# A graph layer's edge stage: query rows in two halves taken by turns, and VectorE's loop begun one product later

### Which function is being tuned?

```python
q = x_norm @ Wq.T + bq                      # one row of 256 for each node
k = x_norm @ Wk.T + bk
v = x_norm @ Wv.T + bv
dk = silu(edge_attr @ Wdk.T + bdk)          # one row of 256 for each edge
dv = silu(edge_attr @ Wdv.T + bdv)
attn = silu(sum(q[dst] * k[src] * dk, axis=1)) * cosine_cutoff(edge_weight)
agg = segment_sum(v[src] * dv * attn[:, None], dst)
out = layernorm(x + x + agg @ Wo.T + bo)
```

### What does the change do?

`q_win` gets a second half. SyncE and TensorE each keep two registers, the half in use now and the one before, and swap them once a visit. SyncE's load of a window waits for the products of the visit before the previous one (`prev2` instead of `prev`). TensorE's products read the half that the register names; in group 0, where TensorE still works on the last group of the visit before, it is the half of before. On VectorE the visit's first product, `gate_rows(0, 0)`, is moved: it runs once ahead of the loops and then at the end of every visit, behind `visit.step()`, so the branch back comes after it; the tail after the loops leaves out its own first one.

```diff
@@ -856,7 +856,7 @@
         low = sb("low", [P, 2, SPAN], F32R)
         idx = sb("idx", [P, BLOCK_TILES], I32)
         kv = sb("kv", [P, BLOCK_TILES, 2 * H], F32)
-        q_win = sb("q_win", [P, 2 * H], F32R)
+        q_win = sb("q_win", [P, 2, 2 * H], F32R)
         place = sb("place", [P, BLOCK_TILES], BF16)
         hot = sb("hot", [P, GROUPS, P, G], BF16)
         hot_t = sb("hot_t", [P, 2, G, P], F32R)
@@ -892,6 +892,11 @@
         def all_visits(eng):
             return eng.value_load(total[0:1, 0:1], min_val=BLOCKS, max_val=BLOCKS * -(-N // P))
 
+        def swap_windows(eng, now, before, spare):
+            eng.reg_mov(spare, now)
+            eng.reg_mov(now, before)
+            eng.reg_mov(before, spare)
+
         def window_row(eng, first, r):
             return nc.s_assert_within(first + r * P, 0, NP - P,
                                       skip_runtime_bounds_check_because="a window starts at or below the largest dst")
@@ -912,6 +917,9 @@
             def _(sp):
                 visit = Visits(sp, "sp_e", "prev prev2 now16 next16")
                 row_before, row_before2 = sp.alloc_register("sp_row_before"), sp.alloc_register("sp_row_before2")
+                window_now, window_before, window_spare = (sp.alloc_register(f"sp_window_{x}") for x in ("now", "before", "spare"))
+                sp.reg_mov(window_now, 0)
+                sp.reg_mov(window_before, 1)
                 sp.reg_mov(row_before, 0)
                 sp.reg_mov(row_before2, 0)
 
@@ -956,11 +964,13 @@
                         load_attr(2, t)
                         load_attr(3, t)
                         sp.wait_ge(go, 1)
-                        sp.wait_ge(q_done[GROUPS - 1][1], visit.prev)
-                        sp.dma_start(q_win[:].bitcast(F32), q_tab[bass.ds(window_row(sp, node, r), P), :]).then_inc(q_landed, 16)
+                        sp.wait_ge(q_done[GROUPS - 1][1], visit.prev2)
+                        half = sp.snap(window_now, min_val=0, max_val=1)
+                        sp.dma_start(q_win[:, bass.ds(half, 1), :].rearrange("p a h -> p (a h)").bitcast(F32), q_tab[bass.ds(window_row(sp, node, r), P), :]).then_inc(q_landed, 16)
                         store_sums(visit.prev2, row_before2)
                         load_idx(1, t)
                         load_prior(row_before)
+                        swap_windows(sp, window_now, window_before, window_spare)
                         sp.reg_mov(row_before2, row_before)
                         sp.reg_mov(row_before, window_row(sp, node, r))
                         visit.step()
@@ -1002,6 +1012,10 @@
             @block.tensor
             def _(pe):
                 visit = Visits(pe, "pe_e", "cur prev prev2 now16")
+
+                window_now, window_before, window_spare = (pe.alloc_register(f"pe_window_{x}") for x in ("now", "before", "spare"))
+                pe.reg_mov(window_now, 0)
+                pe.reg_mov(window_before, 1)
                 preset(pe, turned, 0)
                 for p in range(2):
                     preset(pe, [s[p] for s in gate_done], 1)
@@ -1044,9 +1058,11 @@
                         if s == 0:
                             pe.wait_ge(q_landed, visit.now16)
                     pe.wait_ge(dotted[slot(c, 2)][p], of(c, 2))
+                    window = pe.snap(window_now if c else window_before, min_val=0, max_val=1)
+                    high_q, low_q = (q_win[:, bass.ds(window, 1), part].rearrange("p a h -> p (a h)") for part in (slice(0, H), slice(H, 2 * H)))
                     for k in (2 * p, 2 * p + 1):
-                        nc.tensor.matmul(q_ps[:, k, :], hot_t[:, s % 2, k, :], q_win[:, 0:H], start=True, stop=False)
-                        last = nc.tensor.matmul(q_ps[:, k, :], hot_t[:, s % 2, k, :], q_win[:, H:2 * H], start=False, stop=True)
+                        nc.tensor.matmul(q_ps[:, k, :], hot_t[:, s % 2, k, :], high_q, start=True, stop=False)
+                        last = nc.tensor.matmul(q_ps[:, k, :], hot_t[:, s % 2, k, :], low_q, start=False, stop=True)
                     last.then_inc(q_done[s][p], 1)
 
                 pe.wait_ge(dve_ready, 1)
@@ -1064,6 +1080,7 @@
                             of = visit.of_last
                         gather_q(c, 0, of)
                         gather_q(c, 1, of)
+                    swap_windows(pe, window_now, window_before, window_spare)
                 for c in range(GROUPS):
                     for p in range(2):
                         segment_sum(c, p)
@@ -1200,15 +1217,18 @@
 
                 dve.wait_ge(dve_ready, 1)
                 dve.wait_ge(pool_ready, 1)
+                gate_rows(0, 0)
                 with dve.Fori(0, BLOCKS) as t:
                     n = visits(dve, t)
                     with dve.Fori(0, n) as r:
                         for c in range(GROUPS):
-                            gate_rows(c, 0)
-                            if c == 0:
+                            if c:
+                                gate_rows(c, 0)
+                            else:
                                 dve.wait_ge(hot_ready[GROUPS - 1], visit.prev)
                                 nc.vector.tensor_scalar(place[:], dst_f[:, bass.ds(t * BLOCK_TILES, BLOCK_TILES)], window_f[:, bass.ds(t, 1)],
                                                         steps[:, bass.ds(r, 1)], ALU.subtract, ALU.subtract).then_inc(place_ready, 1)
+                            if c == 0:
                                 dot_rows(c, 0)
                                 one_hot(c)
                             else:
@@ -1224,8 +1244,9 @@
                                 dve.wait_ge(attn_ready[GROUPS - 1], visit.prev)
                                 nc.vector.tensor_copy(cut_now[:], cut[:, bass.ds(t * BLOCK_TILES, BLOCK_TILES)]).then_inc(cut_ready, 1)
                         visit.step()
+                        gate_rows(0, 0)
                 for c in range(GROUPS - 1):
-                    if c < 2:
+                    if c == 1:
                         gate_rows(c, 0)
                     attend(c)
                     if c < 2:
```

### Where does the old version spend its time?

The page is one execution under the profiler, slowest core; times in us unless marked ns, Lnnn a source line. Parts: engine busy times, 40 slices in busy tenths (PEclk is TensorE's granted clock), DMA queues, the critical chain, the costliest instruction groups (busy, mean ns, idle before and its releaser), DMA issues. The chain is left out here.

```text
span 2646.3 us, 53452 instructions
## 1 busy us (share of the span) xinstructions
PE 2305.6 (87%) x12356; PEld 1867.7 (71%) x12356; DVE 2258.3 (85%) x6414; ACT 1883.5 (71%) x4004; POOL 1730.2 (65%) x1828
## 2 busy tenths in 40 slices
PE   5436586999999999999999999999999999999975
PEld 4323344777878788777777778787777778777864
DVE  4267566999999999999999999999999999999965
ACT  1224434787888888788878888888887888888844
POOL 3344304777777777777777777777777777777723
PEclk8768788999999999999999999999999999999987
DMA  9646636999999999999999999999999999999943
GB/s 302 186 72 154 188 119 182 275 273 271 271 278 279 276 273 278 274 275 275 279 272 275 269 281 278 276 281 275 276 276 266 280 277 277 273 273 276 285 150 115
DMA packets 318259, 662.33 MB, mean 250 GB/s; under 512 B 79334, under 2 KB 131666, under 8 KB 318224
## 3 DMA queue, kind: packets, MB, share of 16 engines
q0 software_dynamic: 137824, 446.91, 57.9%
q1 hardware_dynamic: 172272, 205.20, 26.3%
q10 hardware_dynamic: 8128, 9.90, 1.2%
HBM read 602.50 MB, written 59.30 MB: 250 GB/s over the span
## 5 line engine op out<-in xcount | busy, mean ns | idle before, releaser
L979 POOL DMA_INDIRECT e_kv<-kv_tab,e_idx x1604 | 1569.9, 979 | 544.9 <-issue 480.6
L1097 ACT ACTIVATE e_gate_ps<-e_gate_ps 128x1024 f32<-128x1024 f32 x802 | 810.0, 1010 | 379.7 <-PE e_gate_ps L1030 379.7
L1159 DVE TENSOR_TENSOR e_gated<-e_kv,e_gate_ps 128x1024 f32<-128x1024 f32 x804 | 974.8, 1212 | 98.6 <-DMA e_kv<-kv_tab,e_idx 64.3
L1017 PE MATMUL e_sum_ps<-e_gated,e_weighed_hot 128*128 128x256 f32 x3232 | 829.8, 379 | 26.2 <-issue 24.0
L1029 PE MATMUL e_gate_ps<-wd_hi_lo,e_high 128*128 128x512 f32 x1604 | 729.4, 455 | 44.1 <-DVE e_gated L1159 42.0
L1017 PEld LDWEIGHTS e_sum_ps<-e_gated,e_weighed_hot 128*128 128x128 f32 x3232 | 582.2, 189 | 106.7 <-issue 24.8
L1169 DVE CUSTOM_DVE_ANT_0 e_gated<-e_gated,e_q_ps 128x256 f32<-128x256 f32 x1608 | 604.0, 410 | 44.7 <-PE e_q_ps L1049 43.8
L1030 PE MATMUL e_gate_ps<-wd_bias,e_low 128*128 128x512 f32 x1604 | 632.8, 395 | 0.0
L1107 ACT ACTIVATE e_weighed_hot<-e_hot,e_attn 128x128 f32<-128x128 bf16 x1612 | 525.7, 398 | 14.1 <-DVE e_attn L1179 5.0
L1048 PE MATMUL e_q_ps<-e_q_win,e_hot_t 128*128 128x256 f32 x1604 | 405.7, 286 | 54.6 <-issue 54.0
L1029 PEld LDWEIGHTS e_gate_ps<-wd_hi_lo,e_high 128*128 128x128 f32 x1604 | 302.0, 188 | 151.1 <-issue 88.8
(11 more groups left out here) (143 smaller groups left out, 1468.7 us busy)
## 6 DMA issues: line engine op xcount, KB each, us to landing
e_attr<-attr_groups_dram SPq DMA_DIRECT2D x800, 128.0 KB
e_kv<-kv_tab,e_idx POOLq DMA_INDIRECT x1604
e_q_win<-q_tab SPq DMA_DIRECT2D x100, 256.0 KB
sum_tab<-e_sums SPq DMA_DIRECT2D x102, 128.0 KB
e_prior<-sum_tab SPq DMA_DIRECT2D x101, 128.0 KB
q_tab<-l_q_out SPq DMA_DIRECT2D x50, 256.0 KB, 5.8
kv_tab<-l_kv_out SPq DMA_DIRECT2D x50, 256.0 KB, 6.4
xt_tab<-xt_out SPq DMA_DIRECT2D x50, 132.0 KB, 3.5
```

What stands on the lines that cost most here:

```text
L979: pool.indirect_dma_start(kv[:, k, :], None, kv_tab, bass.IndirectOffsetOnAxis(ap=idx[:, k:k + 1], axis=0)).then_inc(kv_landed[k // G][k % ...
L1017: last = nc.tensor.matmul(sum_ps[:, 0:H], weighed_hot[:, c % 2, k, :], gated[:, c * G + k, H:2 * H], start=(c == 0 and k == 0), stop=(c == ...
L1097: nc.scalar.activation(gate_ps[:, 2 * p:2 * p + 2, :], gate_ps[:, 2 * p:2 * p + 2, :], ACT.Silu).then_inc(silu_ready[s][p], 1)
L1159: nc.vector.tensor_tensor(gated[:, pair(s, p), :], kv[:, pair(s, p), :], gate_ps[:, 2 * p:2 * p + 2, :], ALU.mult).then_inc(gated_ready[s] ...
```

### How long did it take before?

| what | value |
|---|---|
| median of three runs | 2660.86 us |
| profiled execution, its own time | 2648.06 us |
| its span in the profile | 2646.3 us |
| mean granted TensorE clock | 0.956 |
| busy share of the span: PE, DVE, ACT, POOL | 87%, 85%, 71%, 65% |
| in the stretch 1200 to 1600 us: PE, DVE, ACT, POOL busy of 400 us | 380.85, 371.59, 324.18, 297.06 us |
| DMA share and granted clock in that stretch | 0.94 and 1.00 |

### What happened to the run time?

Change in run time: -1.3%.

The kernel after takes 2627.12 us (median of eight runs, 2618.57 to 2632.26) against 2661.14 us for the kernel before (eight runs, 2655.33 to 2666.36): a ratio of 0.9872, 95% interval 0.9855 to 0.9888, so 34 us less. The two traces are therefore only 19 us apart, and they show where idle time went better than how much of it.

A forecast was written before the change was run, and what follows sets the result against it. GpSimd's gathers with the issue between them, 2050 of 2097 us, were taken as the floor. Stalls of 44 + 34 = 78 us, capped at 47 us, less 10 us for registers, gave 35 us net: 2626 us, range 2590 to 2672.

The forecast's parts named there:

- With two halves the window's load will be issued early and TensorE's stall ends, 44 us.: Ahead of TensorE's products with query rows: 54.6 us idle, seen again as VectorE's 43.8 us, counted as about 44 us.
- The turned loop frees at most 34 us.: VectorE's branch ahead of a visit's first product, to be hidden behind that product: at most 34 of 98.6 us idle.
- The gathers leave 47 us of the 78 us, and less 10 us for the registers some 35 us remain.: GpSimd's gathers cap the freed 44 + 34 = 78 us at 2097 - 2050 = 47 us; register reads take 10 us.
- The size, 35 us.: Whole kernel: 35 us net gain expected, to 2626 us, with 2590 to 2672 us as the range.
- GpSimd's 2050 us in the sum: GpSimd's gathers, 1569.9 us busy plus 480.6 us between them in issue: a floor of about 20.5 us a visit.
- The registers cost 10 us.: Register reads on TensorE were estimated to cost 0.1 us a visit, 10 us in all.
- The slower case of 2710 us: Address work adding 30 ns to each of TensorE's 32 products a visit costs 96 us; slower by over 0.5%: chance 0.20.

### Why was the prediction right?

The main cause of the measured 34 us is that the load of the query rows no longer waits for the products of the visit before. With two halves and the registers but the load held back as before, and the loop not turned, the kernel took 2693.6 us against 2670.9; letting the load go early, with nothing else changed, made it 2622.8 us on the same chip. The whole change and the change without its turned loop took 2624.4 and 2623.4 us side by side, where the kernel before took 2657.9. And the gain is 34 us and not more because the gathers on GpSimd set the pace of a visit once the stalls are gone: with every second gather left out the same change took 111 us off (2608.3 to 2496.8 us, on two chips; 125 us by the ratios to the kernel before on each).

Point by point:

- *With two halves the window's load will be issued early and TensorE's stall ends, 44 us.* Right. TensorE's idle time ahead of these products fell from 54.6 to 2.9 us, VectorE's behind them from 44.7 to 0.1 us.
- *The turned loop frees at most 34 us.* As an idle time it was read rightly, but as a worth it was mis-sized both ways. Turned alone the kernel gained 25 us (2645.4 against 2670.9). With half the gathers in the kernel before, where VectorE never waited for gathered rows, the loop's branch showed in every one of 90 visits at 0.58 us each, 52.5 us in a stretch of 1850 us, so some 58 us over 100 visits. On top of the two halves it was worth nothing: there VectorE waits for gathered rows, the branch hides behind that wait (9.3 us left of 29.7 without turning), and the turned loop itself leaves 0.26 us ahead of the next instruction in most visits (77 of 89, 20.5 us).
- *The gathers leave 47 us of the 78 us, and less 10 us for the registers some 35 us remain.* The cap is right, and it is what made the number. Between 500 and 2350 us GpSimd's gathers with the issue time between them filled 1805 of 1850 us before and 1826 us after; VectorE's waits for gathered rows rose from 55.2 to 87.7 us. Gathers of half the bytes changed next to nothing (ratio 0.9833 against 0.9872, the intervals overlapping, with a DMA share of 0.62 in place of 0.92), half the number of gathers took some 130 us off. The limit is the number of gathers, not what they carry. With 1 KB for each edge GpSimd had no gap over 0.32 us between 1432 gathers: it was the limit in plain view. That it is GpSimd's own work for each gather, and not its DMA queue, is read from the traces and wasn't tried by itself: with half the gathers, and GpSimd idle about half the time, a gather still took 0.98 us and the gap behind it 0.30 us.
- *The size, 35 us.* That it comes so near to the measured 34 us is partly luck. GpSimd's 2050 us in the sum left out the ordinary gap ahead of those gathers that stand behind an index load; with it GpSimd needs 20.54 us for the 16 gathers of a visit, a visit took 20.98 us, and so 44 us were left over 100 visits, not 47. Of these the kernel after took 24 us in the traces (20.74 us a visit): GpSimd still waits, in 31 of its 1427 gaps, for up to 1.8 us. And the 10 us for the registers, for which no row gave a price, weren't lost. A cap that wasn't quite reached and a cost that didn't come stood against each other.
- *The registers cost 10 us.* Mis-sized. In the kernel as changed they cost nothing that can be measured: without them the ratio is 0.9861 against 0.9872, the intervals overlapping, although TensorE's products with query rows are busy 26.7 us more in the kernel after than in the kernel before. With the load still late the halves and registers made the kernel 23 us slower: they lie in the chain from the last product over the load to the next one, which took 4.97 us in place of 4.57 us on the mean. The slower case of 2710 us needed 0.96 us a visit; even with the load late the visit grew by only 0.44 us (21.42 in place of 20.98 us).

GpSimd's rows have to be read with care. The Trainium skill, "Perfetto Trace Analysis", section "Summary: the profiler window per engine type", says that for a DMA issued by GpSimd the profile's interval ends with the writing of the descriptors and leaves the data's movement out. The trace agrees: the gather's mean was 980 ns with 2 KB for each edge and 988 ns with 1 KB, in the stretch from 500 to 2350 us. The Trainium skill, on the same page in the section "Optimizing DMA Performance", subsection "What 'DMA-bound' means", counts an issuing engine whose track is solid with such slices as a way of being DMA-bound by itself. The trace agrees in part: GpSimd isn't solid, its slices are 0.98 us with 0.30 us between them, so that it shows 76% busy (1398 of 1850 us), but the kernels with half the bytes and with half the gathers behave as if it were.

The Trainium skill, "Advanced Engine Details and Errata", section "Control Flow Timing", gives about 0.05 us for a branch and 0.11 us for one that compares. VectorE's idle time at the loop's end was up to 0.60 us in the trace; there the registers' updates and the load of the visit count stand beside the branches. No run here times a branch by itself, and the measurement is what to plan with.

What stays open: where the turned loop gained its 25 us alone. VectorE's waits fell by 15 us, but its profiled execution lies only 11 us below that of the kernel before, and GpSimd's idle time beyond its ordinary gaps is the same in both (37 and 38 us). The traces of before and after are 19 us apart where 34 us were timed; single executions spread by as much (the eight timed runs of the kernel before by 11 us, with its profiled one 7 us below them).

### What carries over to other kernels?

Before adding up the idle times that a change will end, ask which engine would be solid next, and cap the sum by it: here 78 us of stalls, a cap of 47 us (44 us when every gap is counted), and 34 us measured. To find such a cap, halve the count of the suspect and, apart from it, its bytes; the two runs separate an issuing engine from the bandwidth in one go. Put into the cap everything that passes between two of its instructions, waits or not: GpSimd showed 76% busy and was the limit. And look where an address taken from a register stands: here it cost nothing measurable with the load early, and with the load late, where it stood in the chain through the wait, the chain was 0.40 us a visit longer.

### What did the runs show of the hardware?

- A gather of 128 rows cost GpSimd 0.98 us (0.99 with 1 KB) and about 0.30 us more until the next, whether it fetched 1 KB or 2 KB for each row, and with half as many gathers too; 16 of them made 20.5 us.
- In the kernel after with every second gather left out TensorE ran 1850 us without idle time and VectorE 99.6% of it at the full granted clock of 1.00 (2.4 GHz), at a DMA share of 0.67. TensorE's busy time for one visit fell from 20.1 us, with all gathers, to 19.4 us, so the busy time of before was no floor.
- From the issue of a 256 KB load into the window to the first product that used it passed 4.27 us on the mean of 87 visits of the kernel before (4.45 us from 1424.67 to 1429.12), in a stretch in which the DMA engines were 0.94 busy.
- Reading the half from a register showed on TensorE as 26.7 us more busy time in 3208 products, and not in the kernel's time.
